# Sending a unit's row maxima in one transfer per head instead of four, and reading them back with a stride

## What was changed

Before, each of a unit's four query tiles sent its 128 maxima per head as soon as they were there, in a transfer of 4 bytes per partition, to the columns `i*128 + p` of the row. After, one transfer per head and unit takes all four maxima of a partition (16 bytes), so that the row holds them in the order `4*p + i`. The shift matmul restores the order of the queries by reading the row with a stride of four elements. The transfer is a stage of its own in the plan, 4 steps ahead of the unit, and it signals one semaphore where there were two.

```diff
-Q_AHEAD, MAX_AHEAD, PV_BEHIND, FINISH_BEHIND = 14, 11, 2, 4
+Q_AHEAD, MAX_AHEAD, SHIFT_AHEAD, PV_BEHIND, FINISH_BEHIND = 14, 11, 4, 2, 4
...
+    "max_rows": {"max_row": 32},
...
-    if stage == "max_rows":
-        return {f"max_row{key[0] % 2}": 16 * 2}
...
+def shift(plan, u):
+    plan.put("max_rows", u)
+    yield
...
-        for offset, make, phase in ((Q_AHEAD, q_projection, EARLY_R),
+        for offset, make, phase in ((Q_AHEAD, q_projection, EARLY_R), (SHIFT_AHEAD, shift, EARLY),
...
-            if i % 2:
-                plan.put("max_rows", u, i // 2)
...
-            def max_rows(u, i):
-                sp.wait_ge(*after("row_max", "max_s", u, i))
+            def max_rows(u):
+                sp.wait_ge(*after("row_max", "max_s", u, NT - 1))
                 sp.wait_ge(*after("key_scores", "scores", u - 2, 0))
                 sp.wait_ge(*after("padding", "padding"))
                 for head in range(2):
-                    row = shift_row[u % 2][head * HD:head * HD + 1, i * P:(i + 1) * P].bitcast(F32)
-                    sync.dma_start(row, row_max[u % 2][:, head, i:i + 1]).then_inc(S[f"max_row{u % 2}"], 16)
+                    row = shift_row[u % 2][head * HD:head * HD + 1, :].bitcast(F32)
+                    sync.dma_start(row, row_max[u % 2][:, head, :]).then_inc(S["max_row"], 16)
...
                 if kt == 0:
-                    pe.wait_ge(*after(f"max_row{u % 2}", "max_rows", u, NT - 1))
+                    pe.wait_ge(*after("max_row", "max_rows", u))
                     pe.wait_ge(*after("padding", "padding"))
                     for head in range(2):
                         rows = slice(head * HD, (head + 1) * HD)
-                        tensor.matmul(key_scores[:, head, :], shift_ones[rows, :], shift_row[u % 2][rows, :],
+                        tensor.matmul(key_scores[:, head, :], shift_ones[rows, :], shift_row[u % 2][rows, :].rearrange("k (p i) -> k i p", i=NT),
                                       start=False, stop=True, skip_group_check=True).then_inc(S["key_scores"])
...
             def max_s(u, i):
                 done = before("max_s", "max_s", u, i)
                 dve.wait_ge(*after("relu", "max_d", u, i))
-                dve.wait_ge(*after(f"max_row{u % 2}", "max_rows", u - 2, NT - 1))
+                dve.wait_ge(*after("max_row", "max_rows", u - 2))
```

More of the change, by code:

```diff
@@ L106 @@
     "max_d": {"max_d": 2, "relu": 1}, "max_s": {"max_s": 2, "row_max": 2},
-        "scores": {"key_scores": 2, "exp": 1}, "attend": {"attended": 2}, "raw_out": {"raw_out": 1},
+    "max_rows": {"max_row": 32},
+    "scores": {"key_scores": 2, "exp": 1}, "attend": {"attended": 2}, "raw_out": {"raw_out": 1},
     "add": {"prob_sum0": 1, "prob_sum1": 1},
@@ L628, in after @@
         def after(signal, stage, *key):
-            assert stage in ("load", "load_x", "residual", "store", "k_diff", "k_swap", "max_swap", "max_rows") or signal in SIGNALS[stage], (signal, stage)
+            assert stage in ("load", "load_x", "residual", "store", "k_diff", "k_swap", "max_swap") or signal in SIGNALS[stage], (signal, stage)
             return S[signal], plan.counts.get((signal, stage, *key), (0, 0))[1]
```

## The program it belongs to

```python
xq = xq * scale[None, None, None, :]
xk = jnp.repeat(xk, rep, axis=2)
xv = jnp.repeat(xv, rep, axis=2)
scores = jnp.einsum('bqhd,bkhd->bhqk', xq, xk)
probs = jax.nn.softmax(scores.astype(jnp.float32), axis=-1).astype(xq.dtype)
out = jnp.einsum('bhqk,bkhd->bqhd', probs, xv)
out = out.reshape(B, S, H * D)
return out @ o_w.T + o_b
```

## Baseline

| | us |
|---|---|
| median of 3 executions | 1990.71 |
| lowest, highest | 1985.91, 1991.89 |
| the profiled execution's own time | 1990.71 |
| its span in the trace | 1988.6 |
| PE (TensorE matmul) busy | 1806.5 (91%) |
| ACT (ScalarE) busy | 1165.5 (59%) |
| DVE (VectorE) busy | 1156.8 (58%) |
| POOL (GpSimd) busy | 1010.9 (51%) |

### Profiler output for the unedited kernel

One profiled execution on the slowest core, in us unless ns is written; L12 is line 12 of the kernel. 1 busy time (PEld: TensorE's weight loads), 2 busy tenths in 40 slices (PEclk: granted clock), 3 DMA queues, 4 the chain that ended last, 5 costly groups with the idle time before them and its releaser, 6 DMA issues. The chain is left out here.

```text
span 1988.6 us, 27744 instructions
## 1 busy us (share of the span) xinstructions
PE 1806.5 (91%) x9300; PEld 882.4 (44%) x9300; DVE 1156.8 (58%) x2621; ACT 1165.5 (59%) x1571; POOL 1010.9 (51%) x1010
## 2 busy tenths in 40 slices
PE   3999999999999989999999989989999989998962
PEld 2644454454644445354454435445464434444441
DVE  5365547556466655747457565655637565666454
ACT  3456756657466655666566665665746664666432
POOL 3344546555545554545644554554654455546623
PEclk7799999989999999999999989999999999999985
DMA  5200000100200000010200000010010000000000
GB/s 154 45 12 1 1 12 1 22 12 12 54 12 1 1 22 1 1 32 1 65 12 1 1 1 22 1 22 12 12 43 1 1 1 22 1 1 1 22 0 11
DMA packets 96606, 32.32 MB, mean 16 GB/s; under 512 B 76304, under 2 KB 90704, under 8 KB 96464
## 3 DMA queue, kind: packets, MB, share of 16 engines
q1 hardware_dynamic: 96464, 30.56, 7.4%
HBM read 13.48 MB, written 4.19 MB: 9 GB/s over the span
## 5 line engine op out<-in xcount | busy, mean ns | idle before, releaser
L1237 ACT ACTIVATE probs<-key_scores 128x1024 f32<-128x1024 f32 x512 | 524.3, 1024 | 521.6 <-PE key_scores L969 396.1
L1799 POOL TENSOR_TENSOR prob_sum<-prob_sum,probs 128x512 f32<-128x512 f32 x384 | 506.7, 1320 | 124.3 <-ACT probs L1237 95.7
L989 PE MATMUL attended<-probs,v_all 128*64 128x512 f32 x2048 | 567.3, 627 | 0.1
L1481 DVE CUSTOM_DVE_ANT_0 relu<-max_scores,relu 128x512 f32<-128x512 f32 x512 | 332.9, 688 | 352.5 <-PE max_scores L947 351.6
L969 PE MATMUL key_scores<-q_high,k_chain 64*128 64x512 f32 x2048 | 464.9, 450 | 41.1 <-ACT probs L1237 40.0
L969 PEld LDWEIGHTS key_scores<-q_high,k_chain 64*128 64x128 f32 x2048 | 194.9, 187 | 492.0 <-issue 242.4
L1228 ACT ACTIVATE relu<-max_scores 128x1024 f32<-128x1024 f32 x256 | 261.3, 1021 | 38.4 <-PE max_scores L947 38.2
L947 PE MATMUL max_scores<-k_max,q_high 64*128 64x512 f32 x1024 | 216.5, 419 | 46.8 <-DVE row_max L1481 40.2
L1497 DVE TENSOR_TENSOR running_sum<-running_sum,probs 128x512 f32<-128x512 f32 x320 | 221.9, 693 | 16.8 <-ACT probs L1237 7.9
L1795 POOL TENSOR_TENSOR prob_sum<-probs 128x512 f32<-128x512 f32 x64 | 82.8, 1294 | 265.1 <-PE misc L999 255.0
L969 PE MATMUL key_scores<-q_low,k_chain 64*128 64x512 f32 x1024 | 205.7, 398 | 0.0
(11 more groups left out here) (422 smaller groups left out, 2054.8 us busy)
## 6 DMA issues: line engine op xcount, KB each, us to landing
k_chain<-k_chain SPq DMA_DIRECT2D x32, 256.0 KB, 3.7
shift_row<-row_max SPq DMA_DIRECT2D x512, 0.5 KB, 2.0
buf_a<-in_x SPq DMA_DIRECT2D x8, 512.0 KB, 4.0
k_max<-k_max SPq DMA_DIRECT2D x16, 256.0 KB, 3.7
x_in<-in_x SPq DMA_DIRECT2D x7, 512.0 KB, 4.5
out_x<-buf_b SPq DMA_DIRECT2D x7, 512.0 KB, 2.9
heads_out<-in_qkv_wT SPq DMA_DIRECT2D x1, 1536.0 KB, 8.8
wo<-in_o_wT SPq DMA_DIRECT2D x1, 1024.0 KB, 6.9
```

The lines of the kernel that those rows point to most:

```text
L989: tensor.matmul(attended[head * HD:(head + 1) * HD, :], v_all[:, kt, g * HD:(g + 1) * HD], prob_slot(u, kt, head), start=kt == 0, stop=kt ...
L1237: scalar.activation(probs[(u * KT + kt) % len(probs)][:, :, :], key_scores[:, :, :], ACT.Exp).then_inc(S["exp"])
L1481: vector.tensor_tensor_reduce(out=relu[:, head, :], in0=max_scores[:, head, :], in1=relu[:, head, :], scale=1.0, scalar=-3.4e38, op0=ALU.a ...
L1799: gpsimd.tensor_tensor(prob_sum[1][:, :], prob_sum[1][:, :], probabilities, ALU.add).then_inc(S["prob_sum1"])
```

## Forecast, written ahead of the run

The prediction took TensorE to bound the kernel where the change acts. Fewer transfers would gain 0 to 1 us and slower reads cost 1 or 2 us: 1990.7 + 1.3 = 1992 us, range 1985 to 2008.

## Measured

Run time went up by 0.77%.

The changed kernel took 2007.5 us (median of 4, 2006.7 to 2008.4) where the kernel before took 1991.3 us: slower, ratio 1.0077, 95% interval 1.0054 to 1.0099. Two more executions on record with this result took 2001.8 and 2002.4 us. The ratios in this text are estimates over all executions with a 95% interval, and not quotients of the medians beside them (those two would give 1.0059). The profiled execution of the changed kernel took 2007.98 us, with a span of 2005.0 us and a granted clock of 0.957, against 0.955 before.

What follows compares the result with a forecast made beforehand.

Steps and rivals of the forecast that it cites:

- the likeliest case: Shift matmuls: the spread read streams at the packed pace and nothing changes; a small share of slowing brings 1 or 2 us.
- TensorE bounds the stretch: Where the change acts, TensorE works through matmuls in fixed order with hardly a gap; shift matmuls have no idle time ahead.
- the collected transfer costs no wait: SyncE's transfers: about 3 us of issue and landing against over 12 us until TensorE needs them; expected gain 0 to 1 us.
- The strided read streams at the pace of a packed one: 128 shift matmuls, moving row read 16 bytes apart: each pair still followed after 0.23 us, as with packed rows.
- The rival: Shift matmuls: a memory access per column, 0.23 us more per pair, 15 us over 64 units, about 2004 us; chance four in ten.

## Review

### Why the prediction was right or wrong

The time fell inside the range (1985 to 2008 us), but at its far end, and the likeliest case (no change, 1992 us) did not come. The changed kernel took 2007.5 us against 1991.3 us (ratio 1.0077), and 2003.5 us against 1991.8 us when it was run again (1.0043, 1.0024 to 1.0062). That the range held is luck in part, as one of the two causes of the loss was not in the prediction. The two are the strided read and a shift in the order of other work, and each was measured alone: the kernel before with only the strided read took 1.0032 times its time (1998.4 against 1991.8 us), and with only the order of stages shifted 1.0042 times (2000.5 against 1990.2 us). With only the read undone, the changed kernel still took 1.0032 times the time of before (1998.9 against 1991.8 us).

- **TensorE bounds the stretch, and the collected transfer costs no wait: right.** After the change there is still no idle time ahead of the shift matmuls, the pair that subtracts the maxima of a unit's two heads. With the read packed and the old order kept, the kernel with a quarter of the transfers took 1991.5 us against 1990.2 us (ratio 1.0004, 0.9994 to 1.0015). The 384 transfers saved gained nothing either, as forecast: they held SyncE's queue, which spent 1376.8 of 1988.6 us waiting for maxima. The packets fell by 55299, where 49152 were forecast.
- **The strided read streams at the pace of a packed one: wrong.** This step carried the likeliest case, and no row of the trace before had such a read in it. A shift matmul went from 398 to 619 ns, and the pair holds TensorE for 0.44 us instead of 0.24 us. In a kernel with eight patterns of the same row, every pattern with runs of four neighbouring float32 values took 391 to 402 ns, jumps between the runs or not, and every pattern with runs of one or two took 589 to 626 ns (medians).
- **The rival, 0.23 us for each pair and 15 us in all with at most a tenth hidden: the slower read and the price of a pair were right, the share that shows was not.** Its reason, that each column needs a memory access of its own, is not quite what the patterns show: two neighbouring values in the same 16 bytes took as long (626 ns) as one alone (618 ns). The pairs grew by 14.1 us of busy time, but the stride alone made the kernel only 6.4 us slower (4.4 to 8.4 us). The shift pairs fall behind by 0.20 to 0.25 us per unit for most of the kernel and then catch up 1 to 2 us in a few stretches, around units 12 to 14, 21, 31 and 60. On top of the shifted order the stride showed 4.7 us by the medians (2003.5 against 1998.9 us); by single traces it was 7.9 and 10.3 us, from the last shift pair of the two traces of the changed kernel to that with its read packed. That the sum of the rival, 2004 us, lay so near the measured time comes from two errors that cancel: about half of this cost was hidden, and the second cause was not in it.
- **Where the loss of the other 0.3 to 0.4% comes from was missing altogether.** The prediction took the plan's order as given except for the transfers. But the stage was put into the planner's list whose early work marks a step as crowded, and that put off one cross-attention tile of the sixth chunk of 512 rows and with it 86 stages by one step, in units 51 to 56. VectorE's work then stood ahead of the maxima that TensorE needs, and three small instructions in it took 3.62 us instead of 0.61 us while GpSimd was busy beside them. Every trace with this order has a wait of TensorE of 4.42 to 4.45 us there, and none with the old order has one over 2.41 us. With packed reads and collected transfers, where only the order differs, TensorE waited 2.57 and 4.43 us for VectorE's maxima, the granted clock was at 0.50 (1.2 GHz) behind both waits, and the five units took 143.5 us instead of 132.0 us, with the same 656 matmuls. In the changed kernel itself the waits were 2.34 and 4.42 us, the clock fell at the second, and the five units took 139.8 us against 133.7 us before the change.
- **What stays open.** Where the 1 to 2 us come back in the kernel with the stride alone was not traced to a wait. Around units 12 to 14 the clock differs (0.91 from 425 to 443 us before, 1.00 with the stride), and no run holds it fixed. The stretch of units 51 to 56 lost 11.5 us in the trace of the packed kernel with the new order against that with the old, more than the 7 us that the times show. But that trace was 4.8 us ahead at unit 51 (about 2 us of it by unit 1), although the order up to there is the same, so part of this is from execution to execution.
- **How the two causes combine stays open too.** The changed kernel needed only 2.8 us more for units 51 to 56 than the kernel with the stride alone (139.8 against 137.0 us), and it was 5.2 us behind it before. The changed kernel with only its order put back was not run. The two causes alone make 1.0064 (1.0032 for the stride, 1.0032 for all but the stride), beside 1.0043 and 1.0077 measured for both; so it is not shown whether they add in full. Nor is the share that shows in proportion to the slow pairs: with 40 of 64 pairs slow, a single execution took 8.5 us more.

The Trainium skill ("Advanced Engine Details and Errata", "SBUF Cachelines") says that accesses to a new 16-byte line each are penalised and that two hits per line are enough to hide it. The first half agrees with the 619 ns of the stride of 16 bytes, against 398 ns packed. The second doesn't hold for a float32r moving row here: at two neighbours of every four the median was 626 ns, against 391 ns packed.

### What to carry to other kernels

A layout that makes a transfer cheaper is paid for by whoever reads it. When that is the bounding engine, price the read pattern first: here 0.22 us for each pair of matmuls (14.1 us for 64) bought fewer transfers where transfers cost nothing. When a kernel's order comes from a planner, compare the two orders as well as the diff: a new stage can take a slot that other work was let into, and one displaced tile, with the stages behind it, cost as much as the whole strided read (1.0042 beside 1.0032, intervals that overlap). Time added to the bounding engine shows in part only, and the trace tells how much when the same mark (here the shift pair of each unit) is followed through both kernels. Two executions of one kernel differed there by some us (7.9 and 10.3 us above for the same edit), so the size of an effect is taken from the medians.

### What the runs showed of the hardware

- A matmul of 64x512 float32r took 391 to 402 ns whenever its moving row came in runs of 16 bytes, even when the runs jumped by 32 or 128 bytes, and 589 to 626 ns with runs of 4 or 8 bytes. Strides of 32 and 128 bytes (589 and 591 ns) were slightly faster than 8 and 16 bytes (626 and 618 ns).
- Moving 512 maxima into one partition took a median of 2.0 us from issue to landing with 16-byte pieces, and so did 128 maxima with 4-byte pieces.
- Waits of TensorE of 2.57 and 4.43 us were followed by stretches at a granted clock of 0.50. There six matmuls of 128x512 took 2.93 us against 1.67 us at 1.00, and four of `attended` 1.98 against 1.08 us. The clock did not fall at every such wait: it stayed at 1.00 after one of 2.34 us in the changed kernel and one of 2.41 us in the packed kernel with the old order.
- Three VectorE instructions on 128x64 and 128x4 elements that read two tiles took 1.01 to 1.32 us while GpSimd worked on 128x512 tiles, and 0.16 to 0.23 us with GpSimd idle. A reduction of one tile of 128x64 took 0.22 us in both cases.
